# Graph attention inner loop: transposed one-hots made by TensorE transposes instead of from broadcast node rows

### What is the reference?

```python
xh = (x @ W).reshape(N, H, D)
a_src = jnp.einsum('nhd,hd->nh', xh, att_src)
a_dst = jnp.einsum('nhd,hd->nh', xh, att_dst)
src = jnp.concatenate([edge_index[0], loops])
dst = jnp.concatenate([edge_index[1], loops])
e = jax.nn.leaky_relu(a_src[src] + a_dst[dst], NEG_SLOPE)
m = jax.ops.segment_max(e, dst, num_segments=N)
e = jnp.exp(e - m[dst])
denom = jax.ops.segment_sum(e, dst, num_segments=N)
alpha = e / denom[dst]
msg = xh[src] * alpha[:, :, None]
out = jax.ops.segment_sum(msg, dst, num_segments=N).reshape(N, H * D) + bias
```

### What was edited?

The table of node rows in DRAM, its broadcast loads, the two ScalarE passes over them and the second buffers of transposed one-hots and logits are taken out. TensorE transposes the five one-hot matrices of the half two ahead into two PSUM banks, ScalarE copies them to SBUF in two instructions, and TensorE makes the logits from them. The logits of a half now come behind the sums of the half two before it, where they came ahead of them.

```diff
--- before.py
+++ after.py
@@ -136,7 +136,6 @@
         adj = dram("adj", ((PARTS + MORE) * DG, NP))
         tables = [dram(f"table{n}", (NP, 2 * D)) for n in range(2)]
         own_dram = dram("own_dram", (NP, D))
-        node_rows = dram("node_rows", (SB * P, P))
         gat_table = dram("gat_table", (NP, GW))
         rel_table = dram("rel_table", (2 * NP, D))
         spare = dram("spare", (7, D))
@@ -168,7 +167,6 @@
         ones = sb("ones", [P, P])
         ones_last = sb("ones_last", [P, P])
         part = sb("part", [P, 1])
-        part_less = sb("part_less", [P, 1])
         rdeg = sb("rdeg", [P, T])
         st = sb("st", [P, B, 6])
         mv = sb("mv", [P, B, 2])
@@ -290,7 +288,6 @@
 
 
 
-        HOMES = 4
         X_FIRST = 2
         STORE = 4
         X_EARLY = 3
@@ -326,10 +323,6 @@
             rb = sb("rb", [P, B, D], scope=scope)
             tab_b = sb("tab_b", [P, 2 * STORE, 2 * D], F32R, scope=scope)
 
-            nodes = sb("nodes", [P, HOMES, HALF * P], scope=scope)
-            onehot_t2 = sb("onehot_t2", [P, HALF, P], scope=scope)
-
-        onehots_t = [onehot_t, onehot_t2]
         tab_4 = [tab_b[:, n * STORE:(n + 1) * STORE, :] for n in range(2)]
         tab_3 = tbuf[:].rearrange("p j d -> p (j d)")[:, 0:(B - STORE) * 2 * D].bitcast(F32R).rearrange("p (j d) -> p j d", d=2 * D)
 
@@ -360,6 +353,7 @@
 
 
 
+        HOMES = 4
         homes = [ring[:, 0:HALF, :], ring[:, HALF:U, :], tbuf[:, B - HALF:B, :],
                  rb[:, :, :].rearrange("p j d -> p (j d)")[:, D:D + HALF * GW].rearrange("p (u c) -> p u c", c=GW)]
 
@@ -376,7 +370,8 @@
         FREE = BANKS - 1
         BANK_T, BANK_P = 5, 6
         GB = HALF
-        ps_logs = [psum[:, bank, 0:HALF * 2 * HEADS].rearrange("p (u h) -> p u h", u=HALF) for bank in (7, 5)]
+        ps_oh = psum[:, 5:7, :].rearrange("p b (f c) -> p (b f) c", c=P)
+        ps_log = psum[:, 7, 0:HALF * 2 * HEADS].rearrange("p (u h) -> p u h", u=HALF)
 
         PS1, PS2 = psum[:, 7, 0:D], psum[:, 7, D:2 * D]
         PS1_IN, PS2_IN, PST_IN = psum[:, 6, 0:D], psum[:, 6, D:2 * D], psum[:, 7, 0:D]
@@ -514,7 +509,6 @@
                     share("ga", e, "tile_" + role, T if by == T else K, 1 - start)
                 share("ga", "out_3", "sp_tab0", 16 * K)
                 share("ga", "out_40", "sp_own_out0", 16 * ((K + 1) // 2), 16)
-        share("nodes", "out", "sp_params", 16)
         for ph in LOADS:
             if ph != "in":
                 share(ph, "params", "sp_params" if ph in ("ga", "fi") else "params", 16 * NLOADS[ph])
@@ -608,8 +602,6 @@
                 else:
                     share(g, f"rows{r}", f"gathered_half{r}", loads * HALF)
             if g == "gat":
-                for r in range(HOMES):
-                    share("gat", f"nodes{r}", f"stream{r}", 16 * -(-(HALVES - r) // HOMES))
                 for r in range(GT):
                     share("x", f"again{r}", f"stream{r}", 16 * 2)
                 share("x", "more_again", "x_rows_more", 32 * 2)
@@ -840,9 +832,6 @@
                 if c == 7:
                     sp.wait_ge(*ev("tile_out", 16))
                     sp.dma_start(tile_row, tile_row_dram.rearrange("s p -> (s p)").unsqueeze(0)).then_inc(sem("tile_row"), 16)
-                if c == 10:
-                    sp.wait_ge(*ev("edge_f", 2))
-                    sp.dma_start(node_rows.rearrange("(s p) c -> p s c", p=P), edge_f[:, 1, :, :]).then_inc(sem("nodes_out"), 16)
 
             dense(0, tile_row_in)
             for p in (1, 2):
@@ -862,14 +851,6 @@
             sp.dma_start(acc[:, 0:LAST_AT, :], tiled(gat_table)[:, 0:LAST_AT, :]).then_inc(sem("self_rows"), 16)
             sp.wait_ge(*ev("l2_logits", T + 1))
             params(sp.dma_start, "ga")
-
-            def node_rows_in(n, r):
-                if not isinstance(n, int) or n >= HOMES:
-                    sp.wait_ge(*ev("oh_t", n + 1))
-                sp.dma_start(nodes[:, r, :], node_rows[bass.ds(n * HALF, HALF), :].rearrange("h c -> (h c)").unsqueeze(0)
-                             .broadcast_to([P, HALF * P])).then_inc(sem(f"gat_nodes{r}"), 16)
-
-            by_halves(sp, node_rows_in)
             sp.wait_ge(*ev("mm", U + STEPS))
             for k in range(2):
                 sp.dma_start(rbs[k], rows(res, k)).then_inc(sem("ga_r"), 16)
@@ -1545,12 +1526,18 @@
 
             pe.wait_ge(*ev("dst_tab", 1))
 
-            def logits(n, r, tiles):
-                pe.wait_ge(*ev("oh_t", n + (HOMES + 1)))
-                if not isinstance(n, int) or n >= 2:
-                    pe.wait_ge(*ev("z_less", n - 1))
+            def onehots_T(n, r):
+                pe.wait_ge(*ev("onehot", n * HALF + (ONEHOTS[GAT] + HALF)))
                 for v in range(HALF):
-                    last = nc.tensor.matmul(ps_logs[r % 2][:, v, :], onehots_t[r % 2][:, v, :],
+                    last = nc.tensor.transpose(ps_oh[:, v, :], onehot[:, r * HALF + v, :], ident[:])
+                last.then_inc(sem("oh_T"), 1)
+
+            def logits(n, tiles):
+                pe.wait_ge(*ev("oh_t", n + 1))
+                if not (isinstance(n, int) and n == 0):
+                    pe.wait_ge(*ev("z_less", n))
+                for v in range(HALF):
+                    last = nc.tensor.matmul(ps_log[:, v, :], onehot_t[:, v, :],
                                             dst_tab[:, bass.ds(tiles[v], 1), :].rearrange("p t h -> p (t h)"),
                                             start=True, stop=True)
                 last.then_inc(sem("log_mm"), 1)
@@ -1558,16 +1545,18 @@
             def gat_half(n, r, tiles):
                 ahead = not isinstance(n, int) or n + 2 < HALVES
                 if ahead:
-                    logits(n + 2, (r + 2) % 4, tiles)
-                pe.wait_ge(*ev("onehot", n * HALF + (ONEHOTS[GAT] + HALF)))
+                    onehots_T(n + 2, (r + 2) % 4)
                 for v in range(HALF):
                     pe.wait_ge(*ev("msg", n * HALF + (v + 1)))
                     pe.wait_ge(*ev("summed", n * HALF + (v + 1)))
                     nc.tensor.matmul(psum[:, v, 0:GW], onehot[:, r * HALF + v, :], homes[r][:, v, :],
                                      start=True, stop=True).then_inc(sem("mm"), 1)
+                if ahead:
+                    logits(n + 2, tiles)
 
             for n in range(2):
-                logits(n, n, half_words(nc.tensor, regs, n, 1)[0])
+                onehots_T(n, n)
+                logits(n, half_words(nc.tensor, regs, n, 1)[0])
 
             by_halves(pe, gat_half, lambda n, count: half_words(nc.tensor, regs, n + 2, count) if not isinstance(n, int) or n + 2 + count <= HALVES else
                        half_words(nc.tensor, regs, n + 2, count - 2) + [None] * 2)
@@ -1846,14 +1835,10 @@
                 act.wait_ge(*ev("mm", U + STEPS * g if static else n * HALF + (U + STEPS * g - 3 * HALF)))
                 nc.scalar.copy(idx_slot[:, r * HALF:(r + 1) * HALF], idx[:, bass.ds(n * HALF, HALF)]).then_inc(sem("idx_ready"), 1)
 
-            def make_onehots_t(n, r):
-                act.wait_ge(*ev(f"gat_nodes{r}", n * 4 + (16 - 4 * r)))
-                nc.scalar.activation(nodes[:, r, :], nodes[:, r, :], ACT.Square, bias=part_less[:, 0:1]).then_inc(sem("oh_square"), 1)
-                if not isinstance(n, int) or n >= 2:
-                    act.wait_ge(*ev("log_mm", n - 1))
-                act.wait_ge(*ev("oh_square", n + 1))
-                nc.scalar.activation(onehots_t[r % 2][:].rearrange("p v c -> p (v c)"), nodes[:, r, :], ACT.Relu,
-                                     bias=ones[:, 0:1], scale=-1.0).then_inc(sem("oh_t"), 1)
+            def take_onehots(n):
+                act.wait_ge(*ev("oh_T", n + 1))
+                nc.scalar.copy(onehot_t[:, 0:4, :], ps_oh[:, 0:4, :])
+                nc.scalar.copy(onehot_t[:, 4:HALF, :], ps_oh[:, 4:HALF, :]).then_inc(sem("oh_t"), 1)
 
             def weights(n, r):
                 act.wait_ge(*ev("z_less", n + 1))
@@ -1862,7 +1847,7 @@
                 nc.scalar.activation(homes[r][:, :, D:GW], z_under[:], ACT.Exp, scale=-1.0).then_inc(sem("edge_w"), 1)
 
             def gat_half(n, r):
-                for ahead, f in ((3, lambda: put_indices(n + 3, (r + 3) % 4, GAT, idx_by_dst)), (3, lambda: make_onehots_t(n + 3, (r + 3) % 4)),
+                for ahead, f in ((3, lambda: put_indices(n + 3, (r + 3) % 4, GAT, idx_by_dst)), (2, lambda: take_onehots(n + 2)),
                                  (1, lambda: weights(n + 1, (r + 1) % 4))):
                     if not isinstance(n, int) or n + ahead < HALVES:
                         f()
@@ -1871,8 +1856,8 @@
                 put_indices(n, n, GAT, idx_by_dst)
             act.wait_ge(*ev("zs_clamped", 1))
             nc.scalar.activation(w_self[:], w_self[:], ACT.Exp).then_inc(sem("w_self"), 1)
-            for n in range(3):
-                make_onehots_t(n, n)
+            for n in range(2):
+                take_onehots(n)
             weights(0, 0)
             by_halves(act, gat_half)
 
```

(7 more changed lines are left out.)

### What does the profiler show before the change?

How to read it: one execution, slowest core, us unless ns; L and a number is a source line. 1 busy time by engine, 2 the same in 40 slices (tenths; PEclk the granted TensorE clock), 3 DMA queues, 4 the chain that set the end, 5 groups by cost and what they waited for, 6 DMA issues and landing times.

```text
span 7435.7 us, 105646 instructions
## 1 busy us (share of the span) xinstructions
PE 6182.1 (83%) x26609; PEld 4764.7 (64%) x26610; DVE 3412.4 (46%) x9380; ACT 2089.8 (28%) x5163; POOL 2160.0 (29%) x2472
## 2 busy tenths in 40 slices
PE   5888899999999999666666668999999956776776
PEld 3444477878887777544444456788777845555555
DVE  8876676641111222466666664322233334444444
ACT  2899600000000111222222222222333321222212
POOL 2000100010001111466666631000111126666664
PEclk8977899999999999777777779999999978888878
DMA  4777877787778777544444429778866643333332
GB/s 155 254 258 271 292 274 265 270 323 275 278 287 330 262 250 260 175 128 128 127 129 129 129 74 341 277 272 310 298 229 236 231 134 101 100 100 98 100 101 73
DMA packets 612190, 1547.34 MB, mean 208 GB/s; under 512 B 74359, under 2 KB 237666, under 8 KB 611939
## 3 DMA queue, kind: packets, MB, share of 16 engines
q1 hardware_dynamic: 483795, 1169.79, 44.5%
q0 software_dynamic: 128160, 374.31, 16.5%
HBM read 1240.32 MB, written 304.41 MB: 208 GB/s over the span
## 4 chain that ended last, share of the span: by engine, by line
PE 55%; DVE 15%; issue 10%; another core or an unknown queue 8%; DMA 4%; DVEq 3%; ACT 3%; SPq 1%; ACTq 1%; POOL 0%; POOLq 0%
PE psum L1375 35%; PE psum L1222 4%; PE psum L1660 4%; DVE acc L2617 3%; PE psum L1632 3%; PE psum L1524 2%; DMA slab<-adj 2%; ACT staged L1741 2%; PE psum L1644 2%; DVE ring L2639 2%; DVE hot_j L2346 1%; PE psum L1217 1%; DVE onehot L2608 1%; PE psum L1309 1%
## 5 line engine op out<-in xcount | busy, mean ns | idle before, releaser
L1375 PE MATMUL psum<-X,slab 128*128 128x512 f32 x12495 | 3115.3, 403 | 87.5 <-DVE g_x L2426 45.4
L1375 PEld LDWEIGHTS psum<-X,slab 128*128 128x128 f32 x12495 | 2352.0, 191 | 621.2 <-DVE g_x L2426 111.5
L2617 DVE TENSOR_TENSOR acc<-acc,psum 128x264 f32 (+1 forms) x1660 | 703.3, 424 | 1115.6 <-remote 548.9
L1046 POOL DMA_DIRECT2D table<-s_tab x147 | 80.3, 546 | 1942.9 <-DVE s_tab L2100 1942.9
L1524 PE MATMUL psum<-hot_j,hot_key 128*128 128x392 bf16 x1592 | 539.3, 411 | 108.4 <-ACT psum L1730 69.9
L1566 PE MATMUL psum<-ring,onehot 128*128 128x264 f32 x840 | 338.5, 549 | 215.6 <-DVE ring L2639 213.6
L1137 POOL DMA_INDIRECT ring<-rel_table,idx_slot x420 | 417.0, 993 | 247.6 <-ACT idx_slot L1847 132.1
L1137 POOL DMA_INDIRECT ring<-gat_table,idx_slot x420 | 415.8, 990 | 250.1 <-ACT idx_slot L1847 129.0
L1524 PEld LDWEIGHTS psum<-hot_j,hot_key 128*128 128x128 bf16 x1592 | 227.6, 146 | 400.7 <-issue 364.8
L1699 ACT COPY s_hT<-psum 128x256 f32<-128x256 f32 x273 | 101.8, 373 | 1219.7 <-PE psum L1217 1219.7
L1741 ACT CAST staged<-psum 128x392 fp32r<-128x392 f32 x808 | 410.0, 507 | 110.6 <-PE psum L1524 87.5
(11 more groups left out here) (425 smaller groups left out, 8086.0 us busy)
## 6 DMA issues: line engine op xcount, KB each, us to landing
slab<-adj SPq DMA_DIRECT2D x383, 1344.0 KB, 6.3
slab<-adj SPq DMA_DIRECT2D x313, 896.0 KB, 5.6
adj<-staged SPq DMA_DIRECT2D x808, 196.0 KB, 1.9
X<-table SPq DMA_DIRECT2D x32, 1792.0 KB, 12.7
nodes<-node_rows SPq DMA_DIRECT2D x166, 320.0 KB
table<-s_tab POOLq DMA_DIRECT2D x196, 256.0 KB, 3.1
own_dram<-s_out POOLq DMA_DIRECT2D x147, 128.0 KB, 5.3
g_own<-own_dram POOLq DMA_DIRECT2D x21, 896.0 KB, 7.2
```

Source lines behind the costliest of these rows:

```text
L1375: last = nc.tensor.matmul(sums_of(j), slab[:, slab_at(c), u, j * P:(j + 1) * P], X[:, x_at(p, d), :], start=(d == 0), stop=(d == KT - 1))
L2617: V.tensor_tensor(a, a, psum[:, bank, 0:w], ALU.add).then_inc(sem("summed"), 1)
```

### What were the times without the change?

| | |
|---|---|
| median of 3 runs | 7440.25 us (7437.39 to 7441.79) |
| the profiled execution | 7437.39 us, span 7435.7 us |
| busy share of the span | PE 83%, PEld 64%, DVE 46%, ACT 28%, POOL 29% |
| attention loop | first sums 3075 us, last 4376 us |
| clock granted to TensorE | 0.879 over the span, 0.71 to 0.73 in the attention loop |

### Faster or slower?

The kernel now needs 0.64% more time.

The changed kernel took 7487.62 us (median of 4 runs, 7482.51 to 7490.05) against 7438.82 us before: ratio 1.0064, 95% interval 1.0047 to 1.0082, slower by 49 us.

What follows compares the result with a forecast made beforehand. The prediction took the attention loop to be paced by ten gathers per pair of halves, plus index wait and landing, not the busiest engine. 7440 + 30 (TensorE) - 5 (landings, store) = 7465 us, between 7390 and 7590.

Steps and rivals of the forecast that it cites:

- its term for TensorE: Attention loop: five added transposes per half cost 0.4 us a pair over the mix of clocks, times 83, some 30 us.
- a term that it had put at nothing: Attention loop, ScalarE: two PSUM copies replace two passes and a broadcast load; the sum gives them no time.
- The gathers, not the busiest engine, set the pace: Attention loop: two halves take 15.66 us; ten gathers fill about 12.6, index wait and landing the rest.
- the room at half clock: Pair of halves in the attention loop: TensorE's 13.2 us plus 4.8 for transposes make 18.0, 2.3 over 15.7.
- The ScalarE work is off the path: Attention loop: ScalarE is busy only 2.23 us per half, so taking away its two passes gains nothing.
- Faster landings and the store that goes: Faster landings in the attention loop and one early store removed may return 5 us.
- The other side: Attention loop: 5 us stall per pair hangs on broadcast loads or their DMA share; about 7357 us; faster had chance 0.26.

### Why was the prediction right in its outcome and wrong in its main step?

Forecast were 7465 us and slower, measured 7487.62 us and slower. That the forecast came near is luck: its term for TensorE cost the loop nothing, and a term that it had put at nothing brought the time.

1. **The gathers, not the busiest engine, set the pace: right.** Two halves (ten gathers) took 15.66 us for the gathers, the landing of the last one and the restart. With five transposes a half added to the kernel before and nothing else, the attention loop stayed at 1297 us (1299 before), although TensorE's busy share rose.

2. **TensorE's transposes exceed the room at half clock and cost some 30 us: wrong, this is the step that failed.** The sum added records of 0.48 us to the busy time of the slow halves, 2.3 us over the pair's 15.7, and took 0.4 us of that, without a working, as what lengthens the pair. Alone the transposes cost the loop nothing, as said in 1: they run while TensorE's semaphore increments, by which the other engines learn that its matmuls are done, are held back. These come 3 us and more behind the matmuls' records, all at once, when GpSimd's last gather has landed (a held release), so the stand ends with the gathers and not with TensorE.

3. **The ScalarE work is off the path: wrong for what replaces it.** The prediction put the new copies at nothing, without a reason. The two passes that were taken away were off the path: with them the next gather started 1.22 us behind a held release, and without them, once nothing stood ahead of the index copy, 1.21 us. The two copies of 0.85 us that came instead wait for TensorE's transposes and stand, with the weights, ahead of the copy of the indices in ScalarE's order. After a held release they run first, and GpSimd gets its indices later: from release to next gather 1.88 us on the mean instead of 1.22. With such a wait and the copies added to the kernel before, besides the five transposes, the kernel took 66.5 us longer than with the transposes alone.

4. **The main cause is that GpSimd gets its indices later after each release, as their copy stands behind ScalarE's new wait and copies.** On one chip the kernel before took 7482 us, the changed one 7538 us (both with the same edit of two loads). With the index copy alone moved from ScalarE to the head of VectorE's half the changed kernel took 7505 us: 32.8 of 55.6 us, three fifths of the loss, went with that copy's place behind ScalarE's new wait. The attention loop tells the same: 1293, 1349, 1308 us, while the last gather loop stayed at 1301 to 1303 us. So do the releases: 81 of them with 1.22 us to the next gather make 99 us, 73 with 1.88 us 137 us, 73 with 1.21 us 88 us, and the 38 us between the first two are two thirds of the 56 us by which the loop grew. The edit also cut TensorE's wait for ScalarE's copies from 294 to 55 us, but that wait isn't what cost: with ScalarE's weights put ahead of its copies and nothing else, it stayed at 262 us, and the loop took 1300 us, with 1.44 us from release to gather (another chip).

   Of the other 23 us, the loop holds 15 us. There the gathers themselves are slower than in either other kernel (from first to last start of a group 5.39 us against 5.21 before and 5.25 changed). Over the 166 groups that is 893.9 us against 865.1 before, 29 us more; GpSimd's gaps between groups fell from 268.5 to 255.1 us, and the two together give the 15. Perhaps VectorE's extra copy slows the gathers; that wasn't isolated, nor was the order of logits and sums. The 8 us outside of the loop weren't traced to anything.

5. **Faster landings and the store that goes return 5 us: not seen.** The DMA share of the loop fell from 0.45 to 0.31, and releases still came 1.9 us behind the last gather's end, as before. The first gather of the loop, on one chip, came later and not earlier, at 3123.7 us instead of 3116.3 us.

6. **The other side, that the stall hangs on the broadcast loads: refuted.** They are gone, and the stands are there: 73 held releases instead of 81, each behind the end of a group's last gather, by 1.7 us in the median (1.8 before).

The Trainium skill, page "DMA: Bandwidth & Descriptors", section "Anatomy of one DMA — SWDGE (gpsimd) path", puts a fixed cost of about 2.0 us on a DMA issued from GpSimd, most of it the wait for the confirmed write. The 1.9 us from the last gather's end to its landing and to the release agree with it in size.

### What carries over to other kernels?

Where a loop waits at one release per turn, what counts is what the woken engine does first: put the instruction that restarts the pacing engine ahead of every wait and copy in its queue, or on an engine whose queue is free then. Work added to an engine that stands at that release cost the loop nothing here, however busy its column looked; two small copies of 0.85 us and the weights behind them, between the release and the restart, cost 0.66 us a release on the mean. Before costing added work by busy sums, find in the timeline which event ends the stand and whether the work moves it.

### What did the runs show of the hardware?

TensorE's semaphore increments can be held for microseconds and then come together. In the kernel before, five sums that the records have done by 3617.6 us raised their semaphore at 3620.64 to 3620.83, 0.03 us behind the last recorded landing of GpSimd's gathers; undisturbed ones come 0.02 us behind the record's end. Some 80 such bursts lie in the loop. They appeared where two groups of five gathers ran back to back, and none was left where each group waited for the landing of the one before (1484 us for the loop instead of 1299, so that is no cure). Increments of other engines came through in the meantime: two of VectorE at 3614.89 and 3615.00 us, and one of ScalarE at 3599.93 us in the hold before it. Not every one of TensorE's waits for the last landing either: in the changed kernel that of the logits, done by the record at 3615.98, came at 3619.64 us, 5.7 us ahead of it. Why the back-to-back groups hold them was not found.

The Trainium skill, page "Perfetto Trace Analysis", section "Per-instruction lifecycle: what the profiler-reported window actually captures", says that semaphore waits and their propagation fall outside of an instruction's reported window. The trace agrees that such time lies outside of the record: the matmuls' records end 3 us ahead of the release, and only the times of the semaphores tell it.

Two register loads that read every second 16-bit word instead of whole words cost about 278 us over the stage that builds the edge matrix (7765 against 7488 us, perhaps not on one chip), and masking the loaded values 57 us (7482 against 7425 us, on one chip): register work of the sequencers was on that stage's path.

A kernel's loop can lock into more than one rhythm: the changed kernel showed a loop of 1313.8 us with mostly cycles of three halves and, in two other traces, with the two loads edited, 1345.9 and 1348.8 us with cycles of two and three mixed.
